# All nine probability blocks transposed on VectorE, and the rope product moved from VectorE to GpSimd

## The diff under test

The transposes on TensorE, their PSUM bank's copy and the buffers slowT are gone; VectorE transposes all nine blocks, one of its two transposes now standing between the long and the short row maxima, and the exchange carries nine blocks (2304 bytes a row in place of 1792). The zig buffers go from four to three. In the loop the rope piece is projected into PSUM bank 4, copied to SBUF by ScalarE between the first two exponentials, multiplied by GpSimd in one instruction of 1024 columns, and added by GpSimd in one of 512: the table has rows -sin, cos, sin and the two weight halves change places, so the subtraction becomes part of the sum. The table is loaded with 1.5 MB in place of 1 MB. The rope pieces of the expert stage (e < 11) keep the product on VectorE. The projection of the piece on TensorE now stands before the short scores.

```diff
-        return 6 + e % 2 if e < LATER else 7
+        return 6 + e % 2 if e < LATER else 4
-        zig = [sb(f"zig{s}", [P, 4, 2, FAST, 32], f32) for s in range(RING4)]
-        fastT = [sb(f"fastT{s}", [P, 4, 2, FAST, 32], f32) for s in range(RING4)]
-        slowT = [sb(f"slowT{s}", [P, 2, SLOW, P], f32) for s in range(SLOTS)]
+        zig = [sb(f"zig{s}", [P, 4, 2, QB + 1, 32], f32) for s in range(ZIGS)]
+        fastT = [sb(f"fastT{s}", [P, 4, 2, QB + 1, 32], f32) for s in range(RING4)]
+        raw = sb("raw", [P, 2, 2, QW], f32)
...
 TensorE, each group
-                if 0 <= k < GRPS:
-                    turn_slow(k)
+                for e in pieces_at(k):
+                    if e > LATER:
+                        pe.wait_ge(rope_act, e - LATER)
+                    else:
+                        pe.wait_ge(added, 2 * BLOCKS)
+                    rotary(e)
                 if k + 1 < GRPS:
                     short_scores(k + 1)
-                for e in pieces_at(k):
-                    if k >= LAG + 1:
-                        pe.wait_ge(scaled_done, 4 * (k - LAG - 1) + 2)
-                    pe.wait_ge(rope_dve, e)
-                    rotary(e)
...
 ScalarE
+            def copy_rope(e):
+                act.wait_ge(rope_pe, e + 1)
+                if e >= LATER + 2:
+                    act.wait_ge(rope_pool, e - LATER - 1)
+                copy(raw[:, e % 2], ps[:, rope_bank(e), :].rearrange("p (t n) -> p t n", t=2)).then_inc(rope_act, 1)
...
                     softmax_exp(k + 1, 0)
+                for e in pieces_at(k):
+                    copy_rope(e)
+                if k + 1 < GRPS:
                     softmax_exp(k + 1, 1)
-                if 0 <= k < GRPS:
-                    copy_slow(k)
...
 VectorE
-                if k >= RING4:
-                    dve.wait_ge(in_fast[k % RING4], SWAPS * (k // RING4))
-                nc.vector.transpose(zig[k % RING4][:, :, a].rearrange("p c b n -> p b c n"),
-                                    prob[k % 2][a][:, 0:FAST * P].rearrange("p (b c n) -> p b c n", b=FAST, c=4))\
+                if k >= ZIGS:
+                    dve.wait_ge(in_fast[(k - ZIGS) % RING4], SWAPS * ((k - ZIGS) // RING4 + 1))
+                nc.vector.transpose(zig[k % ZIGS][:, :, a].rearrange("p c b n -> p b c n"),
+                                    prob[k % 2][a][:].rearrange("p (b c n) -> p b c n", b=QB + 1, c=4))\
...
                     row_max(k + 1, 1)
+                if k >= 0:
+                    turn_fast(k, 0)
                 if k + 1 < GRPS:
                     row_max(k + 1, 2)
                     row_max(k + 1, 3)
-                for e in pieces_at(k):
-                    turn(e)
                 if k >= 0:
-                    turn_fast(k, 0)
                     turn_fast(k, 1)
...
 GpSimd, a rope piece
+                    pool.wait_ge(rope_act, e - LATER + 1)
+                    pool.wait_ge(rot_done, e - 1)
+                    nc.gpsimd.tensor_tensor(prod[:, e % 2], raw[:, e % 2].unsqueeze(2).broadcast_to([P, 2, 2, QW]),
+                                            turns(e), ALU.mult).then_inc(rope_pool, 1)
+                    pool.wait_ge(rope_pool, e - LATER + 1)
...
-                nc.gpsimd.tensor_tensor(to[:, 0, :], x1[:, 0, :], x2[:, 1, :], ALU.subtract)
-                nc.gpsimd.tensor_tensor(to[:, 1, :], x2[:, 0, :], x1[:, 1, :], ALU.add).then_inc(rot_done, 1)
+                nc.gpsimd.tensor_tensor(roped[n % 2][:, z // 4, :, quarter(e)], prod[:, e % 2, 0], prod[:, e % 2, 1],
+                                        ALU.add).then_inc(rot_done, 1)
...
-    rope = np.stack([np.cos(angle), np.sin(angle)], 1).astype(np.float32)
+    rope = np.stack([-np.sin(angle), np.cos(angle), np.sin(angle)], 1).astype(np.float32)
```

More of the change, by code:

```diff
@@ L33 @@
 LAG = 3
-SLOTS = LAG + 1
 PAIRS = 2
 GRPS = 4 * PAIRS * UNITS
-FAST = 7
-SLOW = QB + 1 - FAST
 def unit_of(k):
@@ L86 @@
 RING4 = 4
+ZIGS = 3
 def block_kernel(nc, x, wq, w_down, w_kup, w_vup, wo, gate, e_up, e_down, s_up, s_down,
@@ L99, in block_kernel @@
         acc = sb("acc", [P, TILES, P], f32)
-        rope = sb("rope", [P, 2, S], f32)
+        rope = sb("rope", [P, 3, S], f32)
         xT = sb("xT", [P, B * S], f32)
@@ L104, in block_kernel @@
         wkT = sb("wkT", [P, 2 * QUADS, 2, P], f32r)
-        lat = sb("lat", [P, TILES, LAT], f32)
         latp = sb("latp", [P, TILES, LAT], f32)
@@ L135, in block_kernel @@
             comb3 = sb("comb3", [P, TILES, P], bf16, early)
-            sel_raw = sb("sel_raw", [P, ECH * P], f32, early)
+            lat = sb("lat", [P, TILES, LAT], f32, early)
             lower = sb("lower", [P, E, E], f32, early)
@@ L150, in block_kernel @@
             sel = sb("sel", [P, ECH, P], bf16, early)
+            once = ExitStack()
+            with once:
+                sel_raw = sb("sel_raw", [P, ECH * P], f32, once)
             cT = sb("cT", [P, B * S], bf16, early)
         prob = [[sb(f"prob{s}{a}", [P, (QB + 1) * P], f32) for a in range(2)] for s in range(2)]
-        zig = [sb(f"zig{s}", [P, 4, 2, FAST, 32], f32) for s in range(RING4)]
-        fastT = [sb(f"fastT{s}", [P, 4, 2, FAST, 32], f32) for s in range(RING4)]
-        slowT = [sb(f"slowT{s}", [P, 2, SLOW, P], f32) for s in range(SLOTS)]
+        zig = [sb(f"zig{s}", [P, 4, 2, QB + 1, 32], f32) for s in range(ZIGS)]
+        fastT = [sb(f"fastT{s}", [P, 4, 2, QB + 1, 32], f32) for s in range(RING4)]
+        raw = sb("raw", [P, 2, 2, QW], f32)
         oT = [sb(f"oT{s}", [P, 2 * P], f32) for s in range(2)]
@@ L177, in packed_blocks, with turns @@
             return [(r, kb) for r in (0, 2) for kb in range(blocks_of(k, r))]
+        def turns(e):
+            two = rope[:, 0:2, quarter(e)]
+            return bass.AP(two.tensor, two.offset, [two.ap[0], [S, 2], two.ap[1], two.ap[2]])
         def halves(bank, t):
@@ L198, in block_kernel @@
             sem, "long_done short_done max_done exp_done rden_done".split())
-        slow_pe, slow_act, zig_done, pv_done, o_done, proj_pe, scaled_done, ad_done = map(
-            sem, "slow_pe slow_act zig_done pv_done o_done proj_pe scaled_done ad_done".split())
-        rope_pe, rope_dve, rot_done, stored = map(sem, "rope_pe rope_dve rot_done stored".split())
+        zig_done, pv_done, o_done, proj_pe, scaled_done, ad_done = map(
+            sem, "zig_done pv_done o_done proj_pe scaled_done ad_done".split())
+        rope_pe, rope_dve, rope_act, rope_pool, rot_done, stored = map(
+            sem, "rope_pe rope_dve rope_act rope_pool rot_done stored".split())
         in_fast = [sem(f"in_fast{s}") for s in range(RING4)]
@@ L241, in exchange @@
                 for qi in range(4):
-                    sp.dma_start(fastT[s][:, qi], zig[s][32 * qi:32 * qi + 32]).then_inc(in_fast[s], 16)
+                    sp.dma_start(fastT[s][:, qi], zig[k % ZIGS][32 * qi:32 * qi + 32]).then_inc(in_fast[s], 16)
             sp.wait_ge(first_act, 11)
@@ L354, in rotary @@
                     to = ps[:, rope_bank(e), t * QW:(t + 1) * QW]
-                    w = 2 * (n % QUADS) + t
+                    w = 2 * (n % QUADS) + 1 - t
                     if z < 4:
@@ L429, in short_scores @@
                 scores(k, 2, 0)
[L431 to L442, removed]
             def products(k):
                 s, first = k % RING4, QB * (unit_of(k) // QUADS)
-                pe.wait_ge(slow_act, k + 1)
                 pe.wait_ge(in_fast[s], SWAPS * (k // RING4 + 1))
@@ L449, in products @@
                     pe.wait_ge(in_latp, 64)
+                    pe.wait_ge(rope_dve, LATER)
                 if k:
@@ L454, in products @@
                         to = ps[HD * a:HD * a + HD, 6, (r // 2) * P:(r // 2 + 1) * P]
[L455 to L460, removed]
+                        last = nc.tensor.matmul(to, latp[:, first + kb, :], fastT[s][:, :, a, at, :],
+                                                start=(at == 0), stop=(at == QB))
                 last.then_inc(pv_done, 1)
@@ L465, in project @@
                 pe.wait_ge(o_done, k + 1)
-                pe.wait_ge(rope_dve, min(k + LAG + 1 + LATER, PIECES * UNITS))
                 if k:
@@ L698, in turn @@
                 nc.vector.tensor_tensor(prod[:, e % 2], halves_.unsqueeze(2).broadcast_to([P, 2, 2, QW]),
-                                        rope[:, :, quarter(e)].unsqueeze(1).broadcast_to([P, 2, 2, QW]),
-                                        ALU.mult).then_inc(rope_dve, 1)
+                                        turns(e), ALU.mult).then_inc(rope_dve, 1)
             dve.wait_ge(first_act, 10)
@@ L805, in row_max @@
                 if k >= 2:
-                    dve.wait_ge(slow_pe, k - 1)
                     dve.wait_ge(zig_done, 2 * (k - 2) + r % 2 + 1)
@@ L874, in rotate @@
                 n, z = e // PIECES, e % PIECES
-                pool.wait_ge(rope_dve, e + 1)
+                if e < LATER:
+                    pool.wait_ge(rope_dve, e + 1)
+                else:
```

(8 more changed lines are left out.)

## What the kernel has to compute

```python
q = x @ wq.T                      # 16 heads of 64
kv_latent = x @ w_kv_down.T       # 64 wide
k, v = kv_latent @ w_k_up.T, kv_latent @ w_v_up.T
q = q * cos + rotate_half(q) * sin
k = k * cos + rotate_half(k) * sin
scores = q @ k.T / 8 + causal
probs = softmax(scores)
out = (probs @ v) merged over heads @ wo.T
```

## Baseline

| | |
|---|---|
| time, median of 3 runs | 548.92 us (548.21 to 549.2) |
| the profiled execution: span | 551.2 us |
| TensorE matmul, busy | 514.3 us (93%) |
| VectorE, busy | 445.0 us (81%) |
| ScalarE, busy | 366.2 us (66%) |
| GpSimd, busy | 194.3 us (35%) |
| DMA queue of the exchange | 61.3% of 16 engines |
| chain that ended last | TensorE 87%, VectorE 4%, ScalarE 2% |

### Its profile

One profiled execution on the slowest core, in us unless ns is written; L12 is line 12 of the kernel. 1 busy time (PEld: TensorE's weight loads), 2 busy tenths in 40 slices (PEclk: granted clock), 3 DMA queues, 4 the chain that ended last, 5 costly groups with the idle time before them and its releaser, 6 DMA issues.

```text
span 551.2 us, 13026 instructions
## 1 busy us (share of the span) xinstructions
PE 514.3 (93%) x4651; PEld 363.5 (66%) x4658; DVE 445.0 (81%) x921; ACT 366.2 (66%) x972; POOL 194.3 (35%) x271
## 2 busy tenths in 40 slices
PE   3799999997799999999999999999999999999985
PEld 2657767764376776676667766676667676766764
DVE  5495735438899999999999998999999999988860
ACT  2365232235587777777878777777778778888873
POOL 2103502201244444444444444444444444332323
PEclk9689999999799999999999999999999999999999
DMA  9510000600677778777777877777878777788773
GB/s 276 149 39 2 0 1 0 153 1 5 142 182 181 177 193 197 176 182 186 191 171 179 191 198 178 173 174 177 212 186 190 187 175 191 193 207 218 161 182 101
DMA packets 55040, 83.76 MB, mean 152 GB/s; under 512 B 10544, under 2 KB 50368, under 8 KB 54848
## 3 DMA queue, kind: packets, MB, share of 16 engines
q1 hardware_dynamic: 52416, 81.49, 61.3%
q10 hardware_dynamic: 2560, 1.45, 0.9%
HBM read 5.84 MB, written 1.05 MB: 12 GB/s over the span
## 4 chain that ended last, share of the span: by engine, by line
PE 87%; issue 4%; DVE 4%; ACT 2%; DMA 1%; DVEq 0%; POOLq 0%; SPq 0%; POOL 0%; ACTq 0%
PE ps L411 28%; PE ps L459 25%; PE ps L357 6%; PE ps L487 5%; PE ps L440 5%; PE ps L505 5%; PE ps L472 4%; PE ps L359 2%; PE ps L327 1%; PE ps L360 1%; DMA acc<-x 1%; PE ps L373 1%; PE ps L489 1%; PE ps L392 1%; PE ps L332 1%
## 5 line engine op out<-in xcount | busy, mean ns | idle before, releaser
L808 DVE CUSTOM_DVE_ANT_0 prob<-ps,mask 128x1024 f32<-128x1024 f32 (+7 forms) x256 | 181.0, 754 | 32.2 <-PE ps L411 30.0
L629 ACT ACTIVATE prob<-prob,negmax 128x1024 f32<-128x1024 f32 (+7 forms) x256 | 196.3, 776 | 14.0 <-DVE negmax L808 14.0
L411 PE MATMUL ps<-qk 64*128 64x512 f32 (+3 forms) x768 | 161.0, 524 | 13.6 <-DVE negmax L808 12.7
L893 POOL TENSOR_TENSOR acc<-acc,scaled 128x256 f32<-128x256 f32 x128 | 93.4, 729 | 158.6 <-ACT scaled L532 153.5
L821 DVE STREAM_TRANSPOSE zig<-prob 128x896 f32<-128x896 f32 x128 | 134.0, 1085 | 0.0
L459 PE MATMUL ps<-fastT,latp 128*64 128x128 f32 x1792 | 112.0, 276 | 0.4 <-issue 0.4
L411 PEld LDWEIGHTS ps<-qk 64*128 64x128 f32 x768 | 63.8, 187 | 69.8 <-issue 40.8
L459 PEld LDWEIGHTS ps<-fastT,latp 128*64 128x64 f32 x1792 | 96.5, 137 | 17.2 <-issue 13.2
L884 POOL TENSOR_TENSOR roped<-prod 128x256 f32<-128x256 f32 x64 | 46.8, 730 | 152.6 <-DVE prod L698 152.6
L532 ACT ACTIVATE scaled<-ps,rden 128x128 f32<-128x128 f32 x256 | 73.0, 367 | 40.8 <-PE ps L472 40.8
L698 DVE TENSOR_TENSOR prod<-ps,rope 128x1024 f32<-128x1024 f32 x64 | 78.1, 1221 | 3.0 <-PE ps L357 1.6
(11 more groups left out here) (116 smaller groups left out, 437.4 us busy)
## 6 DMA issues: line engine op xcount, KB each, us to landing
fastT<-zig SPq DMA_DIRECT2D x256, 224.0 KB, 4.0
qk<-roped SPq DMA_DIRECT2D x112, 128.0 KB, 3.6
qk<-roped SPq DMA_DIRECT2D x8, 256.0 KB, 5.0
acc<-x SPq DMA_DIRECT2D x2, 512.0 KB, 5.5
rope<-c_rope SPq DMA_DIRECT2D x1, 1024.0 KB, 10.7
wq_raw<-wq ACTq DMA_DIRECT2D x1, 512.0 KB, 6.6
wo_raw<-wo ACTq DMA_DIRECT2D x1, 512.0 KB, 7.7
sel_raw<-c_sel SPq DMA_DIRECT2D x1, 512.0 KB, 7.1
```

The costliest lines, as they stand in the source:

```text
L411: mm = nc.tensor.matmul(to, qk[p][half, 0, rows], qk[p][half, 1, lo:hi], start=True, stop=True)
L629: nc.scalar.activation(row, row, ACT.Exp, bias=negmax[:, col:col + 1], scale=-1.0, accum_out=den[:, col:col + 1]).then_inc(exp_done, 1)
L808: nc.vector.tensor_tensor_reduce(row_sb(k, r), row_ps(k, r), mask[:, S - width:], -1.0, 3e38, ALU.add, ALU.min, accum_out=negmax[:, col:co ...
L893: nc.gpsimd.tensor_tensor(rows, rows, scaled[k % 2][:, a], ALU.add).then_inc(ad_done, 1)
```

## Timing with the edit

The edit cost 5.4% of the run time.

The changed kernel takes 582.53 us (median of 4 runs, 577.39 to 589.19) against 549.06 us before (median of 4 runs): slower, at a ratio of 1.054 (95% interval 1.047 to 1.061). Times are medians of all runs, but ratios leave out slow runs (over 1.5% above the fastest of the same kernel) and, for the experiments, stand against the kernel before as measured beside them, 552.2 us. The profiled execution of the changed kernel took 577.39 us, with a span of 575.6 us.

A forecast was written before the change was run, and what follows sets the result against it. The prediction took the loop through the transpose between the row maxima as the bound, 6.0 us a group: 0.48 us off each of 53 groups, 25 us, hence 524 us, between 512 and 540.

The forecast's parts named there:

- four transposes off TensorE and the rope product off VectorE would free both engines: Attention loop, per group: TensorE falls from 6.36 to 5.7 us, VectorE from 6.01 to 5.5.
- the transpose between the row maxima closes a loop with TensorE: Next long scores wait for the last maximum: 6.24 us in the widest group, 6.0 us taken on the mean.
- GpSimd stays under the group: GpSimd's larger rope product and sum in the attention loop reach at most 5.84 us, just under the group.
- the group of 6.0 us: Mean attention group taken for the forecast: 0.48 us off each of 53 groups with a rope piece, 25 us.
- 6.1 us of DMA: DMA need per group: 5.05 us before, with the exchange's growth adding about a fifth to all bytes.
- a rival with a chance of one in ten: A full DMA queue with one exchange buffer fewer could make the kernel slower; chance of slower 0.10.
- The rival's price: If the full DMA queue held the groups: 6.6 us a group, kernel about 556 us.
- A busy share of 0.78: DMA engines busy 0.78 of the attention stretch before the change, 5.05 us a group.

## Review

### Why the prediction was wrong

The measured loss comes from the DMA exchange, the transfers that put VectorE's transposed squares in place. With copies of queries and keys (2 x 128 KB), a group's transfers grew from 4 x 224 + 2 x 128 KB to 4 x 288 + 2 x 128 KB, that is from 1.18 to 1.44 MB (1 KB taken as 1024 bytes). In the four kernels that carried the wider rows, the stretch from 150 to 500 us moved 208 to 212 GB/s, so 1.44 MB need 6.8 to 6.9 us; the mean group measured 6.70 (422.2 us over 63, the last few without copies). Before, 1.18 MB at that rate needed 5.6 us and fitted into a group of 6.31. The queue that issues the transfers waited 72.5 us of that stretch for VectorE before, and 3.5 after. With the exchange sending only the old 1792 bytes of each row, and nothing else of the change undone, the changed kernel took 526.35 us. With the exchange sending 2304 bytes a row from three source buffers in place of four, the kernel before took 583.41, and VectorE never waited for a buffer there.

- That four transposes off TensorE and the rope product off VectorE would free both engines: right. Where no new pair of heads begins, a group fell from 6.29 us to 5.78.
- That the transpose between the row maxima closes a loop with TensorE, so that a group takes 6.0 us on the mean and the kernel 524 us: the size came out once the bytes were taken away. With the old bytes sent, the groups took 5.96 us and the kernel 526.35 us. That the loop sets this length is argued: no run moved the transpose out from between the maxima.
- That GpSimd stays under the group, at 5.84 us or less: right; 5.1 us measured, and with the product cut to an eighth the kernel still took 583.24 us.
- The step that failed: the group of 6.0 us was put into the sum although the same text worked out 6.1 us of DMA for it. A need of 6.1 us in a group of 6.0 is a share over 1, so the DMA was the limit by the prediction's own numbers and not a rival with a chance of one in ten. The need itself was sized well: a share of 0.89 of 6.7 us is 6.0 us.
- The rival's price was too low as well: 6.6 us a group and 556 us, where 6.70 us and 582.53 were measured. It took 556 as 8 us over the time before, from 6.6 against 6.48; the groups of before average 6.31 us over the whole loop, since ten of the last ones, without a rope product on VectorE, take 5.25 to 5.78 us.
- A busy share of 0.78 leaves less room than it seems. Busy time grows with the bytes: 81.49 MB in 0.613 x 551.2 us and 98.79 MB in 0.712 x 575.6 us are both 241 GB/s. But the share stopped at 0.87 to 0.89 in every kernel with the wider rows, so the room above 0.78 was about an eighth, where the bytes grew by a fifth, and a faster group asks for the same bytes in less time on top. What keeps the share under 0.9 is open.

The loss stands where the trace puts the wait, at the first scores of each new pair of heads: the 15 intervals from one group to the next that hold them grew from 6.38 us to 9.66, since the copies of the pair's queries and keys share the queue with the exchange. It is not made there: with these copies moved ahead of the exchange the kernel still took 579.7 us, and the wait went over to the exchange's own users.

### What to carry to other kernels

When work moves off a full engine, divide the bytes of each queue by the new, shorter step before believing the step: here a queue at a share of 0.78 was full once the bytes rose by a fifth. Where a wait for a transfer appears, change the bytes and the order in separate runs; here moving the copies ahead moved the wait (579.7 us), and sending the old bytes removed it (526.35 us). Moving the last two blocks from TensorE's transposes to the exchange bought engine time with bandwidth, and that pays only as far as the queue has room: with the old bytes, which leave part of the blocks behind, the change would have been worth 5.6%.

### What was not expected of the hardware

Over 350 us the exchange levelled below one: a share of 0.87 to 0.89 and 208 to 212 GB/s in the four kernels with the wider rows, whose engines did different work. The page of the changed kernel shows 275 GB/s in the first fortieth of the span, so the engines can move more in other transfers. Each transfer of the exchange, and of the queries and keys, reads 32 partitions.

The Trainium skill, in "SBUF — State Buffer", section "Door 1: The DMA port swizzle", says that a range of 32 partitions reaches only half of the 16 DMA ports and gives about 218 GB/s as its asymptote. The 208 to 212 GB/s here agree with it in size, but two things speak against it as the ceiling. Single fortieths of the changed kernel's loop moved 227 and 237 GB/s. And the four transfers of an exchange read four different ranges, with several under way at once: one was issued about every 1.2 us and landed 5.2 us later. Whether transfers laid out over all partitions would go faster was not tried, so this stays a possible explanation and not a finding.

In one of the long intervals, of 10.96 us, the stall of TensorE cost more than its length. The engine ran products until 306.89 us and then stood still until 310.13, when its next weights were loaded for the new queries and keys; these are the stretches before, at and after the restart (length; busy us of TensorE, its weight loads, VectorE, ScalarE, GpSimd; granted clock, DMA share, GB/s):

```profile
304.70:306.90 2.20, 2.19 (x38) 1.95 (x36) 2.20 (x6) 1.71 (x5) 1.96 (x3) 1.00 0.96 212
310.10:314.50 4.40, 4.33 (x20) 2.54 (x20) 0.91 (x1) 0.38 (x2) 0.00 (x0) 0.66 0.90 204
317.70:321.00 3.30, 3.21 (x23) 2.13 (x24) 2.79 (x5) 2.29 (x11) 3.09 (x3) 1.00 0.92 211
```

The granted clock, 1.00 ahead of the stall, was 0.66 on the mean after the idle time, a mixture of the levels 1.2 and 2.4 GHz, and the first eight score matmuls took 3.40 us, against 1.99 for eight of the same largest shape in the kernel before, at a granted clock of 1.00.
